# Graph attention on one core: two products of the identity with itself ahead of each step's near products

**Profile.** The page is one execution under the profiler, slowest core; times in us unless marked ns, Lnnn a source line. Parts: engine busy times, 40 slices in busy tenths (PEclk is TensorE's granted clock), DMA queues, the critical chain, the costliest instruction groups (busy, mean ns, idle before and its releaser), DMA issues. The chain is left out here.

```text
span 4403.3 us, 55730 instructions
## 1 busy us (share of the span) xinstructions
PE 3111.5 (71%) x12662; PEld 2488.0 (57%) x12662; DVE 3427.4 (78%) x9147; ACT 2219.7 (50%) x5988; POOL 1970.5 (45%) x2404
## 2 busy tenths in 40 slices
PE   3544443666667666676674768989888888988875
PEld 2434332445555555555553657777777777777754
DVE  8999995777767677777776558888888888888877
ACT  3245542433444344443444646656665666666657
POOL 1000003555555555565550066666666666666400
PEclk9777776788878788887787989999999999999988
DMA  2111005666666566665654465666555555655461
GB/s 61 36 53 34 12 24 157 182 183 185 189 182 184 175 188 186 185 196 180 183 169 125 119 178 163 164 164 164 164 162 163 160 164 160 168 157 162 109 125 58
DMA packets 295232, 635.64 MB, mean 144 GB/s; under 512 B 78196, under 2 KB 147122, under 8 KB 294656
## 3 DMA queue, kind: packets, MB, share of 16 engines
q0 software_dynamic: 141312, 463.96, 36.9%
q1 hardware_dynamic: 153602, 168.11, 13.6%
HBM read 587.26 MB, written 44.65 MB: 144 GB/s over the span
## 5 line engine op out<-in xcount | busy, mean ns | idle before, releaser
L2375 POOL DMA_INDIRECT area<-d_xr,col x880 | 896.1, 1018 | 735.0 <-DVE area L2612 286.6
L1938 POOL DMA_INDIRECT low<-d_qv,col x516 | 525.1, 1018 | 397.1 <-DVE at_pv L2108 230.9
L2468 PE MATMUL ms_near_a<-low,ms_hotT 128*128 x1760 | 563.0, 403 | 133.7 <-DVE area L2581 77.5
L1984 PE MATMUL at_out<-at_pv,at_hot 128*128 128x264 f32 x1760 | 585.6, 464 | 40.0 <-DVE area L2150 29.3
L1964 PE MATMUL at_kx<-area,tab_c 128*128 x1760 | 532.0, 432 | 32.6 <-ACT tab_c L2038 31.7
L2469 PE MATMUL ms_near_c<-tab_c,ms_hotT 128*128 x1760 | 552.0, 396 | 0.0
L1938 POOL DMA_INDIRECT tab_c<-d_qv,col x352 | 360.6, 1025 | 287.0 <-DVE at_pv L2108 183.6
L2468 PEld LDWEIGHTS ms_near_a<-low,ms_hotT 128*128 128x128 f32 x1760 | 341.8, 198 | 217.5 <-issue 167.7
L1964 PEld LDWEIGHTS at_kx<-area,tab_c 128*128 128x128 f32 x1760 | 388.4, 223 | 119.1 <-issue 41.5
L1984 PEld LDWEIGHTS at_out<-at_pv,at_hot 128*128 128x128 f32 x1760 | 376.3, 227 | 120.6 <-issue 45.2
L2488 PE MATMUL ms_out<-ms_more,ms_hot 128*128 128x257 f32 x1408 | 377.4, 392 | 70.4 <-DVE ms_hot L2602 65.5
(11 more groups left out here) (362 smaller groups left out, 6629.8 us busy)
## 6 DMA issues: line engine op xcount, KB each, us to landing
tab_c<-by_dst_marks SPq DMA_DIRECT2D x110, 512.0 KB
ms_near_no<-by_src_near SPq DMA_DIRECT2D x110, 224.0 KB
area<-d_xr,col POOLq DMA_INDIRECT x880
d_qv<-low SPq DMA_DIRECT2D x10, 1120.0 KB, 5.0
low<-d_qv,col POOLq DMA_INDIRECT x528
d_xr<-mid_hm SPq DMA_DIRECT2D x5, 1128.8 KB, 6.1
tab_c<-d_qv,col POOLq DMA_INDIRECT x352
first_x<-in_x_dram SPq DMA_DIRECT2D x5, 1120.0 KB
```

The costliest lines, as they stand in the source:

```text
L1938: pool.indirect_dma_start(out=ring[t.slot][:, k, :], out_offset=None, in_=m.d_qv, in_offset=bass.IndirectOffsetOnAxis(ap=col[:, t.h, k, 0: ...
L1984: last = TE.matmul(out[:, p % 2, 0:AW], hot[:, t.h % 2, j, :], pv[:, t.h % 2, j].rearrange("p h d -> p (h d)"), start=(k == 0), stop=(k == ...
L2375: pool.indirect_dma_start(out=far_rows(t, p)[:, k, :], out_offset=None, in_=m.d_xr, in_offset=bass.IndirectOffsetOnAxis(ap=col[:, t.h, SPA ...
L2468: TE.matmul(near_a[:, (SPAN * p + k) % 4, 0:TW], rows, m.tab_a[:, bass.ds(at, TW)], start=True, stop=True)
```

**Timings so far.**

| | before |
|---|---|
| time, median of 3 | 4412.02 us (4411.58 to 4427.22) |
| the profiled execution's own time | 4405.47 us |
| its span in the trace | 4403.3 us |
| PE busy | 3111.5 us (71%), 12662 instructions |
| PEld busy | 2488.0 us (57%) |
| DVE busy | 3427.4 us (78%) |
| ACT busy | 2219.7 us (50%) |
| POOL busy | 1970.5 us (45%) |
| mean granted TensorE clock | 0.852 of full |

**Computes.**

```python
h = jnp.maximum(_layernorm(x, axis=-1), 0.0)
q = (h @ Wq + bq).reshape(n, HEADS, DIM_OUT)
k = (h @ Wk + bk).reshape(n, HEADS, DIM_OUT)
v = (h @ Wv + bv).reshape(n, HEADS, DIM_OUT)
scores = jnp.einsum('ehd,ehd->eh', q[src], k[dst]) / jnp.sqrt(DIM_OUT)
m = jax.ops.segment_max(scores, dst, num_segments=n)
e = jnp.exp(scores - m[dst])
z = jax.ops.segment_sum(e, dst, num_segments=n)
p = e / jnp.maximum(z[dst], 1e-16)
out = jax.ops.segment_sum(v[src] * p[:, :, None], dst, num_segments=n)
x = x + out.reshape(n, HEADS * DIM_OUT)
# then the second layer (messages between edges' ends, an MLP, an exponential map)
```

**Modification.** Ahead of the two near products of each step, after the same wait, TensorE multiplies the 128x128 float32 identity by itself twice, each into the first 128 of the 256 columns which the near product of that half then overwrites. Nothing reads the results.

```diff
                     if before.exists():
                         pe.wait_ge(mixed, before.n * SG + p + 1)
                     for k in range(SPAN):
+                        TE.matmul(kx[:, p, k * DIM:k * DIM + P], m.ident[:, :], m.ident[:, :], start=True, stop=True)
+                    for k in range(SPAN):
                         last = TE.matmul(kx[:, p, k * DIM:(k + 1) * DIM], hotT[:, t.h % 2, (SPAN * p + k) * P:(SPAN * p + k + 1) * P],
                                          m.keys[:, bass.ds(at, DIM)], start=True, stop=True)
                     last.then_inc(kx_in, 1)
```

**Outcome.** Faster: a run takes 0.84% less time than it did.

The change made the kernel 0.8% faster: 4375.99 us median of 12 runs (4334.95 to 4396.19) against 4411.8 us for the kernel before in the same rounds (12 runs, 4392.39 to 4431.9), a ratio of 0.9916 with a 95% interval of 0.9885 to 0.9946. The profiled execution took 4371.35 us. Repeated later in another set, the ratio was 0.9928 (0.9899 to 0.9956).

What follows compares the result with a forecast made beforehand. The prediction took neither TensorE nor VectorE alone to bound the attention stage. A delay of 220 us, partly repaid by a higher clock, left about 1.5 us per window, some 80 us: 4490 us, range 4370 to 4600 us.

Steps and rivals of the forecast that it cites:

- What bounds the stage: Attention stage: neither TensorE nor VectorE alone; VectorE's 2.4 us a step paces quick stretches, leaving TensorE 0.5 us of slack.
- The size of the added work: Two added products per attention step: 0.45 to 0.84 us at the full clock, about 0.9 us or more at half.
- the cost of the delay: Attention steps: VectorE waits for TensorE's delayed products, about 4 us per window, 220 us in all.
- The gain from the clock: Attention stage: clock rises from 0.81 to near 0.9, returning about half of 3.5 us per window; slow stretches shorten.
- The other side: Attention stage: clock carried over short idles, slow steps vanish, 2 us less per window, about 4300 us; faster had chance 0.22.

**Why the prediction was wrong.**

The main cause of the outcome is TensorE's clock. With two added products of 128 columns per step the kernel took 4352.72 us; with the same two products of 8 columns, the same weight loads and the same 2.20 us step at the full clock, it took 4383.17 us, and the kernel before 4388.26 us, all on one chip. The granted clock of the attention stage was 0.88, 0.82 and 0.83 in that order. So the columns streamed gave about 30 us and the delay of the added instructions took nothing that can be measured there (ratio 0.9991, interval 0.9965 to 1.0018). The columns act by ending the spells of low clock sooner: of 1540 us of the stage, cut into slices of 1 us, the clock was low (under 0.75 of full) for 354 us with 128 columns and for 563 us with 8, in 57 and 56 spells. With four added products per step the same comparison was plainer: 4362.2 us with 128 columns at a clock of 0.94, 4456.49 us with 8 columns at 0.83.

- **What bounds the stage.** The prediction said that neither TensorE nor VectorE bounds it alone, that VectorE's 2.4 us a step sets the pace in the quick stretches, and that TensorE has 0.5 us of slack there. The first held: a step lasts 3.5 us on average, with VectorE busy for 2.6 us of it. The 2.4 us added up durations that overlap, and so did TensorE's 1.9 us; by the starts the two paces are 2.13 us and 1.75 us, so the slack was about 0.4 us and the added 0.45 us filled it. One pair of added products, a step of 2.20 us, cost nothing beside a kernel before of 4388 us and 48 us beside one of 4310 us; a second pair, a step of 2.65 us, cost with 8 columns 99 us more (4357.39 to 4456.49 us).
- **The size of the added work.** It was put at 0.45 to 0.84 us per step at the full clock and about 0.9 us at the half. In the trace of the change it is 0.45 us (1207.98 to 1208.43) and 0.85 us (1221.86 to 1222.71), the low end at the full clock and a little under the estimate at the half. The weight loads did not set this time, as the upper end assumed: with products of only 8 columns the same loads passed in 0.36 us.
- **The step that failed: the cost of the delay.** The prediction charged 4 us per window of eight steps, 220 us in all, because four small products of the softmax chain stand behind the near products and because steps at the half clock have no slack. The 8-column control has that delay, 0.36 us at the full clock and 0.72 us at the half, in every step including those four. It cost nothing against a kernel before of 4388 us, and 48 us (1.2%) in another set, where the kernel before took 4310 us. Both are far below 220. Counting a delay as lost wherever an engine is seen to wait behind it was the mistake. VectorE waited 406 us in 1540 us of the stage before and 409 us with the control, at other places: 67 us less ahead of two parts of the chain, 65 us more ahead of a third. That the one makes up for the other fits these totals and is not shown wait by wait.
- **The gain from the clock.** The prediction named it, with the right direction and nearly the right size: from 0.81 "to near 0.9". It came to 0.89 in the stretch where that 0.81 was read, 1000 to 1500 us, and to 0.87 over the stage. The worth was put at half of 3.5 us per window with something on top, about 140 us with the shorter slow steps. TensorE's two old groups of products did lose 78.8 us of busy time (532.0 to 498.2 us and 585.6 to 540.6 us), about 1.4 us per window. But the stage became only 24 us shorter there, 31 us in the repetition. Both sides of the sum were several times too large. The likely common reason, argued and not tested by itself, is that the stage hangs less on TensorE than was assumed; the sign of the small difference of two large terms was then left to chance.
- **The other side.** The prediction's case of a faster kernel was that the added work carries the clock over the short idles, so that the slow steps vanish, and hides in the 0.5 us of slack, for 4300 us. Its direction came true, with a chance of 0.22, and so did the hiding, beside the kernel before of 4388 us. The slow steps did not vanish: 354 of the 1540 us were still low, after 506 us before. Nor was it the columns that carried the clock over idles, for with 8 columns the clock fell as often as with 128 (56 and 57 spells); they brought it back sooner. A third of the hoped-for 112 us came.

On the clock, the Trainium skill's page "TensorE: Matmul & The Clock Gate" (section "Part 1: The HAM clock gate (the "warmup" mystery)") says that the low rate is the default and that recent activity of the array releases it, between two rates. The traces agree on the two levels, with the same sums taking 1.05 us or 2.10 us. They add a warning on reading activity off the profile: with 8 columns TensorE was busy for 1266.20 of 1540 us, with none of the added products for 1057.18 us, and the clock was 0.82 and 0.83; with 128 columns it was busy for 1214.20 us at 0.88. The clock can't be foretold from the busy time of the profile.

What stays open is why the kernel before took 4310 us in one set and 4388 to 4412 us in the others, and whether the change gains there too: it was not run in that set. The 8-column control lost 1.2% there and nothing beside a kernel before of 4388 us, so a smaller gain, or none, is possible on such a chip. The 8-column kernel itself took 4357 us there and 4383 us in the later set, 26 us apart where the kernel before was 79 us apart; and the mean clock of the whole kernel before was 0.864 there and 0.853 later (medians over the runs). Nor is it known what holds the stage to some 28 us a window where neither engine is full. ScalarE waits for nearly half of it ahead of the exponential of the softmax (707 of 1540 us in the kernel before, 679 us in the control), and part of that wait (330.3 us in 25 cases in the control) has no releaser in the profile.

**What to carry to other kernels.**

Work that does nothing can pay when an engine's clock depends on its activity, if it fits into slack. Here a padded step of 2.20 us, beside a VectorE that needs 2.13 us in a quick step and 2.6 us on average, gained 0.7 to 0.8%. A step of 2.65 us was 1.2% slower than no padding, but on another chip, where two products of 128 columns were not tried, so these runs don't place the limit. To tell what such padding does, compare it with the same instructions at fewer columns: their difference is the clock, and the rest is the delay. And before a delay on a chain between engines is charged in full, ask whether the engine at its end would have waited anyway, at this place or the next. Single waits mislead, since they move from place to place; the sum of an engine's waits doesn't explain either, since with the same work it is the stage's length over again. A kernel that has the delay and not the benefit, run beside the kernel before, answers it.

**What the runs showed of the hardware that was not expected.**

- Two float32 products of 8 columns with full 128x128 weights occupy TensorE for 0.36 us, two of 128 columns for 0.45 us, a step of either at 2.20 us. Sixteen times the columns took 0.09 us more and alone moved the clock, from 0.82 to 0.88.
- The added columns did not make TensorE's clock fall less often. In the 1540 us of the stage it fell 57 times with 128 columns and 56 times with 8, but the low spells lasted 6 us on average instead of 10 us.
- The granted clock did not follow the busy share. In the kernel with four 8-column products TensorE was busy for 1402.28 of 1540 us at a clock of 0.83; with four of 128 columns it was 1342.20 us at 0.94. A lower clock itself lengthens the busy time, so part of this is effect.
- The same kernel took 4310, 4388 and 4412 us in three sets, a spread of 2.4%, three times the effect under study. Only kernels run side by side could be compared.
